# Selective scan in fp32 on eight cores: the x_dbl products and the softplus sums move in TensorE's order, and two small jobs of GpSimd are done in pairs

## What was changed

- TensorE's three x_dbl products stood together at the end of a step. The first now stands there and waits for the loaded u alone; the other two stand in the next step, behind the third and fourth block of transposes, and the last of them waits for the part of u that ScalarE reverses.
- The identity products that add |x| and the logarithm stood behind the first two blocks of transposes. The logarithm's now stands behind the third block and that of |x| behind the fourth. The transposes back to y come one block later.
- ScalarE takes the logarithm from the buffer with -(1+exp) and a scale of -1, in place of the buffer with exp and a bias of 1.
- GpSimd makes dt*u for two tiles in one operation (3 in a chunk, not 6), with u broadcast, and copies the carries of two states in one operation (8 in a chunk, not 16). VectorE's wait for the carries is put in terms of pairs.

```diff
-        def u_of(m, k):
+        def u_of(m, pair):
             u = uu[:, m % 2]
-            return u[:, 2, ::-1] if k in (2, 3) else u[:, k // 4, :]
+            return (u[:, 0, :], u[:, 2, ::-1], u[:, 1, :])[pair].unsqueeze(1).broadcast_to([128, 2, T])
...
-            def times_u(m, i):
-                pool.wait_ge(dt_ready, KT * m + i + 1)
+            def times_u(m, pair):
+                ks = slice(2 * pair, 2 * pair + 2)
+                pool.wait_ge(dt_ready, KT * m + 2 * pair + 2)
                 wait(pool, dBu_ready, 2 * N * (m - 1))
-                pool.tensor_tensor(du[:, m % 2, i, :], dt[:, m % 2, i, :], u_of(m, i), ALU.mult).then_inc(du_ready, 1)
+                pool.tensor_tensor(du[:, m % 2, ks, :], dt[:, m % 2, ks, :], u_of(m, pair), ALU.mult).then_inc(du_ready, 2)
             def keep_carry(g):
+                n, slot = g % N, (g - 1) % H_RING
+                last = h[:, slot:slot + 2, :, T - 1] if slot + 1 < H_RING else h[:, ::-2, :, T - 1]
                 pool.wait_ge(scanned, KT * (g + 1))
-                pool.tensor_copy(carry[:, g % N, :], h[:, g % H_RING, :, T - 1]).then_inc(carry_kept, 1)
+                pool.tensor_copy(carry[:, n - 1:n + 1, :], last).then_inc(carry_kept, 2)
...
             for step in STEPS:
-                if is_state(step - 1):
+                if is_state(step - 1) and step % 2 == 0:
                     keep_carry(step - 1)
                 if is_state(step + 1):
                     state(step + 1)
-                if made := piece(step, DU_AT):
-                    times_u(*made)
+                if (made := piece(step, DU_AT)) and made[1] % 2:
+                    times_u(made[0], made[1] // 2)
...
             def log_of_sum(m, i):
-                act.wait_ge(exp_neg_done, KT * m + i + 1)
-                act.activation(ll[:, i % 2, :], ee[:, i % 2, :], ACT.Ln, bias=one).then_inc(ln_done, 1)
+                act.wait_ge(one_plus_exp, KT * m + i + 1)
+                act.activation(ll[:, i % 2, :], ww[:, i % 2, :], ACT.Ln, scale=-1.0).then_inc(ln_done, 1)
...
-                    wait(dve, carry_kept, g - H_RING + 1)
+                    wait(dve, carry_kept, (g - H_RING) // 2 * 2 + 2)
...
-            def xdbl(m):
+            def start_xdbl(m):
                 wait(pe, dt_ready, KT * m)
+                pe.wait_ge(u_in[m % 2], 64 * (m // 2 + 1))
+                pe.matmul(MIX[0:XC, :], wx[:, 0, 0, :], uu[:, m % 2, 0, :], start=True, stop=False)
+            def add_to_xdbl(m):
+                pe.matmul(MIX[0:XC, :], wx[:, 0, 2, :], uu[:, m % 2, 2, ::-1], start=False, stop=False)
+            def finish_xdbl(m):
                 pe.wait_ge(u_reversed, m + 1)
-                o, u = MIX[0:XC, :], uu[:, m % 2]
-                pe.matmul(o, wx[:, 0, 0, :], u[:, 0, :], start=True, stop=False)
-                pe.matmul(o, wx[:, 0, 1, :], u[:, 1, :], start=False, stop=False)
-                pe.matmul(o, wx[:, 0, 2, :], u[:, 2, ::-1], start=False, stop=True).then_inc(xdbl_psum, 1)
+                pe.matmul(MIX[0:XC, :], wx[:, 0, 1, :], uu[:, m % 2, 1, :], start=False, stop=True).then_inc(xdbl_psum, 1)
...
             for g in STEPS:
-                if is_state(g - 1):
-                    turn_h(g - 1, 0)
-                    turn_h(g - 1, 1)
-                if made := piece(g, LOG_AT):
-                    add_to_delta(*made, abs_done, ab)
-                if made := piece(g, FINISH_AT):
-                    add_to_delta(*made, ln_done, ll)
                 for b in range(TB):
-                    if b >= 2 and is_state(g - 1):
+                    if is_state(g - 1):
                         turn_h(g - 1, b)
-                    if is_state(g - 2):
-                        add_block(g - 2, b)
+                    if b == 2 and (made := piece(g, FINISH_AT)):
+                        add_to_delta(*made, ln_done, ll)
+                    if b == 3 and (made := piece(g, LOG_AT)):
+                        add_to_delta(*made, abs_done, ab)
+                    if b == 2 and (made := piece(g - 1, XDBL_AT)):
+                        add_to_xdbl(made[0])
+                    if b == 3 and (made := piece(g - 1, XDBL_AT)):
+                        finish_xdbl(made[0])
+                    if b >= 1 and is_state(g - 2):
+                        add_block(g - 2, b - 1)
+                if is_state(g - 2):
+                    add_block(g - 2, TB - 1)
                 if made := piece(g, LOG_AT):
                     add_to_delta(*made, exp_neg_done, ee)
                 if made := piece(g, XDBL_AT):
-                    xdbl(made[0])
+                    start_xdbl(made[0])
```

## The computation

```python
x_dbl = xl @ W_x                                  # 768 channels -> 6 + 16 + 16
dt_r, Bm, Cm = x_dbl[..., :dr], x_dbl[..., dr:dr + n], x_dbl[..., dr + n:]
delta = jax.nn.softplus(dt_r @ W_delta + b_delta)
# _selective_scan, for each position t:
dA = jnp.exp(dt[:, :, None] * A)
h = dA * h + (dt * u_t)[:, :, None] * B_t[:, None, :]
y = jnp.einsum('bdn,bn->bd', h, C_t) + Dv * u_t
```

## Where the time went without the edit

| | before |
|---|---|
| median of 3 executions | 3092.23 us (3085.75 to 3100.26) |
| the profiled execution, its own time | 3083.91 us |
| its span, slowest core (all cores) | 3082.1 us (3032.1 to 3082.1) |
| VectorE (DVE) busy | 2654.5 us, 86% |
| GpSimd (POOL) busy | 2391.4 us, 78% |
| TensorE (PE) busy | 2389.0 us, 78% |
| ScalarE (ACT) busy | 2364.2 us, 77% |
| chain that ended last, by engine | POOL 39%, DVE 23%, issue 15%, PE 14%, ACT 2% |

### Profiler output for the unedited kernel

The page is one execution under the profiler, slowest core; times in us unless marked ns, Lnnn a source line. Parts: engine busy times, 40 slices in busy tenths (PEclk is TensorE's granted clock), DMA queues, the critical chain, the costliest instruction groups (busy, mean ns, idle before and its releaser), DMA issues.

```text
span 3082.1 us, 42458 instructions; the slowest of 8 cores (3032.1 to 3082.1 us)
## 1 busy us (share of the span) xinstructions
PE 2389.0 (78%) x13184; PEld 1680.4 (55%) x13184; DVE 2654.5 (86%) x2393; ACT 2364.2 (77%) x3849; POOL 2391.4 (78%) x1158
## 2 busy tenths in 40 slices
PE   4977787888787887888878777878877799873279
PEld 1545665666666666566666565655666322431269
DVE  3857999999999999999999999999999654699634
ACT  1447999899999999999998998999988333388512
POOL 1318999999999999999999999999999553401340
PEclk6889999999999999999999999999999655775579
DMA  5151111212211112111111121111112772346430
GB/s 136 61 142 44 46 46 45 56 35 61 57 35 56 50 40 56 50 47 56 46 45 56 35 59 54 41 56 46 35 46 60 184 173 58 131 171 234 159 86 10
DMA packets 89471, 224.03 MB, mean 73 GB/s; under 512 B 14324, under 2 KB 20190, under 8 KB 88319
## 3 DMA queue, kind: packets, MB, share of 16 engines
q1 hardware_dynamic: 85024, 208.34, 23.5%
q0 software_dynamic: 4224, 12.98, 1.5%
HBM read 144.56 MB, written 76.71 MB: 72 GB/s over the span
## 4 chain that ended last, share of the span: by engine, by line
POOL 39%; DVE 23%; issue 15%; PE 14%; ACT 2%; another core or an unknown queue 2%; DMA 2%; SPq 2%; DVEq 1%; POOLq 0%; ACTq 0%
POOL arena L715 35%; DVE arena L1157 15%; PE bank L1488 3%; PE bank L1489 3%; DVE arena L1127 3%; PE bank L1566 3%; POOL arena L696 3%; DVE arena L1244 2%; ACT arena L998 1%; PE bank L1532 1%; SPq L520 1%; POOL carry L701 1%; DMA arena<-in_win 1%; DVE arena L1223 1%
## 5 line engine op out<-in xcount | busy, mean ns | idle before, releaser
L1157 DVE TENSOR_TENSOR_SCAN arena<-bank,carry,arena 128x512 f32<-128x512 f32 x1728 | 2045.6, 1260 | 59.5 <-ACT bank L895 58.6
L715 POOL TENSOR_TENSOR arena<-arena 128x1536 f32<-128x1536 f32 x576 | 1976.5, 3456 | 0.0
L1437 PE MATMUL bank<-cst,arena 128*128 128x128 f32 x10368 | 1288.6, 281 | 353.9 <-DVE arena L1157 340.3
L1437 PEld LDWEIGHTS bank<-cst,arena 128*128 128x128 f32 x10368 | 1186.9, 145 | 672.9 <-DVE arena L1157 536.9
L895 ACT ACTIVATE bank<-arena,aneg 128x512 f32<-128x512 f32 x1728 | 1193.3, 691 | 106.8 <-DVE arena L1157 104.1
L905 ACT ACTIVATE arena<-bank,cct 128x384 f32<-128x384 f32 x1152 | 651.5, 566 | 67.7 <-PE bank L1437 66.7
L1432 PE MATMUL bank<-arena,cst 128*128 128x512 f32 x648 | 343.0, 613 | 5.0 <-ACT arena L877 4.8
L696 POOL TENSOR_TENSOR arena<-arena 128x512 f32<-128x512 f32 x108 | 138.4, 1281 | 57.2 <-DVE arena L1145 57.2
L1244 DVE TENSOR_TENSOR_SCAN arena<-arena 128x768 f32<-128x768 f32 x88 | 155.3, 1807 | 5.6 <-ACT arena L998 2.9
L1532 PE MATMUL bank<-arena 96*128 96x384 f32 x288 | 130.7, 617 | 33.2 <-DVE arena L1227 31.5
L1566 PE MATMUL bank<-y,w 128*128 128x384 f32 x576 | 112.4, 347 | 34.0 <-issue 34.0
(11 more groups left out here) (133 smaller groups left out, 1935.0 us busy)
## 6 DMA issues: line engine op xcount, KB each, us to landing
arena<-bc_d SPq DMA_DIRECT2D x144, 512.0 KB, 4.7
h_d<-arena SPq DMA_DIRECT2D x96, 384.0 KB, 2.4
arena<-u_d SPq DMA_DIRECT2D x54, 256.0 KB, 3.9
arena<-u_d SPq DMA_DIRECT2D x54, 128.0 KB, 4.1
z_d<-arena SPq DMA_DIRECT2D x18, 256.0 KB, 2.3
u_d<-arena SPq DMA_DIRECT2D x4, 1152.0 KB, 6.5
yf_d<-arena SPq DMA_DIRECT2D x18, 256.0 KB, 4.0
yb_d<-arena SPq DMA_DIRECT2D x18, 256.0 KB, 4.0
```

The lines of the kernel that those rows point to most:

```text
L715: pool.tensor_tensor(dbu[:, g % DBU_RING, ks, :], du[:, c % 2, ks, :], b, ALU.mult).then_inc(dBu_ready, 1)
L1157: dve.tensor_tensor_scan(h[:, g % H_RING, k, :], DA[k % 2][:, :], dbu[:, g % DBU_RING, k, :], carry[:, n, k:k + 1], ALU.mult, ALU.add).the ...
L1437: return pe.matmul(to, of, ident, start=first, stop=True, is_transpose=True, skip_group_check=True)
```

## Timing with the edit

Run time went down by 1.6%.

| | before | changed |
|---|---|---|
| median | 3088.99 us (3083.95 to 3100.26, 4 runs) | 3039.81 us (3038.1 to 3040.84, 4 runs) |
| ratio to before | | 0.9839, 95% interval 0.9813 to 0.9864 |
| span of the profiled execution, slowest core | 3082.1 us | 3039.0 us |
| last scan of the scan stage ends, on that core | 2401.5 us | 2355.4 us |
| one chunk of 512 positions | 120.0 us | 117.1 us |

The kernel became 49 us faster; 3050 us had been predicted, in a range of 3032 to 3078. The scan stage alone ends 46 us earlier. A chunk is measured from one dt*u operation of GpSimd to the same one of the next chunk, as a mean over 15 chunks. In both profiles the cores of one die end 40 to 50 us behind the other die's; that arises after 2700 us, beyond the scan stage, whose busy times are alike on all eight cores.

The account below looks back on a forecast made before the run. With VectorE's stall gone, GpSimd was to bound the scan stage: 117.3 us of work plus 0.3 us of waits, 117.6 us a chunk against 120.0, times 18 chunks, 43 us less. Predicted 3050 us, 80% between 3032 and 3078.

Parts of the forecast that it names:

- two limits, one behind the other: Scan stage: VectorE with its stall at 120.0 us a chunk; with the stall gone, GpSimd becomes the limit.
- The stall was traced to TensorE's wait for ScalarE's reversal: x_dbl: TensorE waits 2.8 us before its products, decays come late, VectorE idles 3.4 us a chunk; the change removes it.
- GpSimd as the next limit: Scan stage, stall gone: GpSimd has 117.3 us of work a chunk, still above VectorE's 116.6 us.
- The savings: GpSimd: eight fewer carry copies save about 1.1 us a chunk, three fewer dt*u operations 0.35 us.
- The allowance of 0.3 us a chunk: Scan stage: 0.3 us for waits that are left, added to GpSimd's work to give 117.6 us a chunk.
- the count of 18 chunks: Scan stage: the saving per chunk, 117.6 us against 120.0, was taken 18 times.
- The 43 us of the forecast: Whole kernel: total saving expected, from 117.6 us a chunk against 120.0, times 18 chunks.
- The softplus products behind the third block: TensorE: new order costs nothing; 3.1 us lead moves back roughly 1.7, leaving a few tenths beyond the logarithm product's 1.1 us.
- The strongest case against: Softplus products reach VectorE 0.6 us late, 108 times: 65 us lost against 43 won, 3114 us; slower by over 0.5%: 0.05.

## Review

### Why the prediction was right: two limits, one behind the other

**What made the kernel faster.** It took 49 us less (3089 to 3040 us, ratio 0.9839, 0.9813 to 0.9864), because a chunk of the scan stage, 512 positions, went from 120.0 to 117.1 us. Of these 2.9 us, 1.4 come from the end of a stall of VectorE: TensorE waited 2.8 us for a preparation by ScalarE and then ran for some us at a lower granted clock, so that its transposes and what hangs on them came late, 3.4 us a chunk on VectorE. The other 1.5 come from less work on GpSimd, which is had only behind the first and in full only with the new order of the softplus sums. With the split of the x_dbl products alone a chunk took 118.6 us and the kernel 24 us less. With GpSimd's pairs alone a chunk took 119.8 to 120.0 us and the kernel the same time (0.9989, 0.9953 to 1.0025). With split and pairs, but the old order of the sums and of the transposes back to y, a chunk took 117.4 us.

**The stall was traced to TensorE's wait for ScalarE's reversal of a part of u: right as far as it went, with one part not named.** With that reversal merely a step earlier, and the three products still together, a chunk took 118.6 us as with the split, and the kernel 0.9927 of before. The part not named is the clock. Behind its 2.8 us wait, TensorE ran the products at a granted clock of 0.62, in 4.3 us; without the wait they took 2.6 us at 1.00. In two of 128 such blocks of the kernel before, the clock stayed at 1.00 behind the same wait. There VectorE stalled for 1.5 us, against 2.8 to 3.2 us at 0.60 to 0.68 and 4.5 us at 0.50. So about half of the 3.4 us is the wait and half the clock behind it. An estimate from these rows: with 1.5 us of stall VectorE would need 116.6 + 1.5 = 118.1 us a chunk, less than GpSimd's 118.6, and the wait alone would have cost the kernel next to nothing. The Trainium skill, "TensorE: Matmul & The Clock Gate", Part 1, says that a gate sets the clock by how busy the engine has been recently; by that rule a wait also costs something after its end, and the trace agrees, 0.62 behind the wait and 1.00 where it is gone, but for the two blocks named.

**GpSimd as the next limit, with 117.3 us of work: right.** In the changed kernel it is busy 1700 of 1700 us and a chunk takes 117.1 us. The savings were forecast at 1.1 us for the carries and 0.35 us for dt*u. The carries measure eight copies at 0.15 us, 1.2 us, as a pair takes hardly longer than a single one; with single carries put back the chunk rose by 1.0 us. The dt*u operations measure three times 2 x 1.22 - 2.30 us, 0.4 us. The Trainium skill, "Perfetto Trace Analysis", Optimizing Scalar/DVE Operations, states of ScalarE and VectorE that grouping into larger operations can improve throughput if the engine is saturated. On GpSimd here the trace agrees, with both cases: no gain while it had 1.2 us of idle time a chunk, and when it had none, 1.0 us for the carries alone.

**The allowance of 0.3 us a chunk for waits left over: this term was off, and so was the count of 18 chunks.** Nothing was left to pay: VectorE's remaining idle time, 6.8 us in 1700, hides behind GpSimd. GpSimd's work was also 0.2 us a chunk less than the sum had. So a chunk lost 2.9 us and not 2.4. But a full distance from one chunk's dt*u operations to the next comes only 16 times in either kernel; the stretches ahead of them and behind the last gave about 1 us together. By the means over all 16, 119.95 and 117.13 us, they make 45 us, and the last scan ends 46 us earlier. The 43 us of the forecast came close partly by luck: with 16 chunks its 2.4 us would have given 38. The other 3 us of the 49 lie beyond the scan stage, within the spread of the times before (3084 to 3100 us), and no run explains them.

**The softplus products behind the third block were said to cost nothing: right, and the forecast missed that they give something.** In the changed kernel the logarithm's product starts at 1601.30 us and VectorE reads the sum at 1602.63 us, so 3.1 us of lead in the kernel before became 1.3 us, and 0.3 us beyond the product's 1.0 us are left:

```profile
1601.30 1.02 PE L1441 MATMUL bank<-arena,cst 128*128 128x512 f32 x2
...
1602.63 0.66 DVE L1148 SCALAR_TENSOR_TENSOR arena<-arena,bank 128x512 f32<-128x512 f32 x1
```

That margin is thin, but no scan or softplus operation waits for it. With only the old order put back, of these products and of the transposes back to y, the cores' mean chunks took 117.3 to 117.6 us and not 117.1. About once a chunk VectorE stalled for 0.8 us behind a stretch of lower clock (a mean of 0.69), in which an identity product ahead of the transposes took 1.9 us and not 1.0. With GpSimd at 117.1 us and VectorE at 116.6 us of work, only 0.5 us a chunk can be hidden. It is not settled whether the products' place or that of the y transposes keeps the clock up; they were not tried apart. The one profile of each kernel can't rule out that the clock differed for another reason: with single carries, and the new order, four cores showed 0.98 as the mean of the stage, where the changed kernel shows 1.00.

**The strongest case against was slower, 3114 us, with VectorE 0.6 us late in six steps of a chunk.** It did not occur: VectorE waited for none of these products, with the 0.3 us of margin above.

### What to carry to other kernels

When two engines are both nearly full, work out each one's busy time per period and the longer one's stalls: removing the stall gains only down to the other engine's work, and cutting the other engine's work gains nothing until the stall is gone. Here the one half alone gave 24 us, the other nothing, and the whole change 49 us. When a block of products waits for another engine's small preparation, try first to do the preparation earlier: moving one ScalarE copy by a step gave as much here as splitting the block, 118.6 us a chunk with either. Where an engine has no idle time left, merging its small operations pays about the fixed time of those taken away (eight copies of 0.15 us gave 1.0 us a chunk), so a few tenths of a microsecond are worth counting.

### What the runs showed of the hardware that was not expected

- The x_dbl products, six matrix instructions of 512 columns in fp32, took 4.3 us after TensorE had waited 2.8 us and 2.6 us without the wait, at granted clocks of 0.62 and 1.00. Behind the same wait the clock was not the same from block to block, a mean of 0.50 to 1.00 over the next 4.3 us, and VectorE's stall followed it, 4.5 to 1.5 us.
- GpSimd's copy of 12 carries on each partition took as long as that of 6 within 0.01 us, 0.18 us with 0.15 to 0.16 us to the next start; a tensor operation of 1024 elements took 2.35 us against 1.28 us for 512.
- Once GpSimd is the limit, the chunks are even to 0.1 us (117.0 to 117.2 over 15 chunks), while those of the kernel before spread from 118.5 to 121.3 us; its longest chunks hold the stalls of 4.5 us, behind a clock of 0.50.
